# Order of two GpSimd steps in a fused transformer block: head-norm power ahead of weight centring

**Profiler page.** The page is one execution under the profiler, slowest core; times in us unless marked ns, Lnnn a source line. Parts: engine busy times, 40 slices in busy tenths (PEclk is TensorE's granted clock), DMA queues, the critical chain, the costliest instruction groups (busy, mean ns, idle before and its releaser), DMA issues.

```text
span 2653.5 us, 42010 instructions
## 1 busy us (share of the span) xinstructions
PE 2618.0 (99%) x15820; PEld 1318.7 (50%) x15820; DVE 1646.9 (62%) x2677; ACT 1467.7 (55%) x2174; POOL 469.0 (18%) x339
## 2 busy tenths in 40 slices
PE   6999999999999999999999999999999999999999
PEld 3444444444444444444444333365757575666657
DVE  7788887788888788888888512344343535353421
ACT  4787787777777788888788786412121211111110
POOL 2432332222222222222222000110101010010100
PEclk9999999999999999999999999999999999999999
DMA  7513311133332133233333322402020211202000
GB/s 234 95 36 79 79 36 34 46 74 72 69 74 49 46 74 76 72 83 77 77 84 80 111 74 80 157 15 96 13 84 25 72 60 37 72 24 84 13 19 19
DMA packets 257862, 179.10 MB, mean 67 GB/s; under 512 B 172745, under 2 KB 211087, under 8 KB 256953
## 3 DMA queue, kind: packets, MB, share of 16 engines
q1 hardware_dynamic: 257370, 176.37, 25.1%
q10 hardware_dynamic: 288, 0.04, 0.0%
HBM read 96.49 MB, written 41.06 MB: 52 GB/s over the span
## 4 chain that ended last, share of the span: by engine, by line
PE 95%; DVE 1%; DMA 1%; SPq 1%; ACT 1%; issue 1%; POOL 0%; DVEq 0%; ACTq 0%
PE at_ps L1864 19%; PE at_ps L1200 18%; PE at_ps L1183 18%; PE at_ps L1890 14%; PE at_ps L1237 11%; PE at_ps L1211 8%; PE at_ps L1220 4%; PE at_ps L1883 1%; PE at_ps L1826 1%; PE at_ps L1843 1%; DMA ml_held<-head_rden 1%; PE at_ps L1918 0%; PE at_ps L1261 0%; DMA st_wm_first<-in_L_cond_b_mod 0%; PE at_ps L219 0%
## 5 line engine op out<-in xcount | busy, mean ns | idle before, releaser
L755 ACT ACTIVATE at_p<-at_ps 128x1024 f32<-128x1024 f32 x1024 | 1040.0, 1029 | 332.2 <-PE at_ps L1183 327.4
L1200 PE MATMUL at_ps<-at_p,at_v 128*37 128x512 f32 x2304 | 590.3, 592 | 0.0
L935 DVE TENSOR_TENSOR at_rest_of_p<-at_p,at_pr 128x1024 bf16<-128x1024 f32 x448 | 553.0, 1234 | 15.4
L623 POOL TENSOR_TENSOR at_tssq<-at_tssq,power 128x8 f32<-128x8 f32 x112 | 276.6, 2470 | 880.3 <-DVE at_tssq L899 879.7
L1864 PE MATMUL at_ps<-ml_w2s,ml_hid 128*128 128x288 f16 x3348 | 414.9, 286 | 0.0
L1890 PE MATMUL at_ps<-ml_xhi,ml_w 128*128 128x512 f16 x1296 | 381.9, 379 | 0.0
L1864 PEld LDWEIGHTS at_ps<-ml_w2s,ml_hid 128*128 128x128 f16 x3348 | 327.5, 98 | 82.0
L1211 PE MATMUL at_ps<-at_pr,at_vr 128*101 128x512 f32 x896 | 365.1, 489 | 1.3 <-DVE at_pr L927 1.2
L927 DVE CAST at_pr<-at_p 128x1024 fp32r<-128x1024 f32 x448 | 314.6, 702 | 80.8 <-ACT at_p L755 78.5
L1183 PE MATMUL at_ps<-at_qk_even 109*64 109x512 f16 (+1 forms) x1536 | 308.7, 382 | 3.7 <-DMA at_qk_even<-at_stk 1.9
L1183 PE MATMUL at_ps<-at_qk_odd 109*64 109x512 f16 (+1 forms) x1658 | 308.7, 381 | 0.0
(11 more groups left out here) (189 smaller groups left out, 2282.2 us busy)
## 6 DMA issues: line engine op xcount, KB each, us to landing
head_sums<-at_oT SPq DMA_DIRECT2D x256, 72.0 KB
ml_held<-head_sums SPq DMA_DIRECT2D x64, 256.0 KB
at_xy<-in_L_cond_w SPq DMA_DIRECT2D x34, 288.0 KB
w_halves<-at_wq SPq DMA_DIRECT2D x68, 144.0 KB
at_xy<-in_x SPq DMA_DIRECT2D x32, 288.0 KB, 2.9
ml_x<-in_x SPq DMA_DIRECT2D x8, 1152.0 KB, 5.5
out<-ml_x SPq DMA_DIRECT2D x7, 1152.0 KB, 4.5
ml_held<-head_rden SPq DMA_DIRECT2D x24, 216.0 KB
```

The costliest lines, as they stand in the source:

```text
L623: pool.tensor_tensor(tssq[:, 1, :], tssq[:, 1, :], keep.power[:, 0:QK], ALU.pow).then_inc(t_rstd, 1)
L755: act.activation(p[:, s % NP, :], ps[:, 2 * (s % 2):2 * (s % 2) + 2, :].rearrange("p a n -> p (a n)"), ACT.Exp).then_inc(exp_done, 1)
L935: nc.vector.tensor_tensor(rest_of_p[:, n % NL, :], p[:, s % NP, :], pr[:, n % NZ, :].bitcast(F32), ALU.subtract).then_inc(low_p_ready, 1)
L1200: last = nc.tensor.matmul(acc[a * HP:a * HP + RW, bank_of(U)], v32[:, (G % 2) * NT + 2 * s + a, h, :], p[:, s % NP, a * CH:(a + 1) * CH], ...
```

**Timings so far.**

| | before |
|---|---|
| time, median of 3 runs | 2655.33 us (2653.53 to 2655.83) |
| profiled execution: time, span | 2655.33 us, 2653.5 us |
| granted TensorE clock, mean | 0.997 |
| TensorE busy | 2618.0 us (99%) |
| TensorE weight load busy | 1318.7 us (50%) |
| VectorE busy | 1646.9 us (62%) |
| ScalarE busy | 1467.7 us (55%) |
| GpSimd busy | 469.0 us (18%) |
| chain that ended last, TensorE's share | 95% |
| one attention unit (start to start of `high_word` in two successive units) | 12.46 us |

**Computes.**

```python
mod = jax.nn.swish(c) @ w_mod + b_mod
sh_msa, sc_msa, g_msa, sh_mlp, sc_mlp, g_mlp = jnp.split(mod, 6, axis=1)
xn = _ln(x) * (1 + sc_msa[:, None, :]) + sh_msa[:, None, :]
qkv = xn @ w_qkv + b_qkv
...
q = _ln(q, g_q)
k = _ln(k, g_k)
attn = jax.nn.softmax(jnp.einsum('bhqd,bhkd->bhqk', q, k) * HD ** (-0.5), axis=-1)
o = jnp.einsum('bhqk,bhkd->bhqd', attn, v)
o = o.transpose(0, 2, 1, 3).reshape(B, N, H) @ w_proj + b_proj
x = x + g_msa[:, None, :] * o
xn2 = _ln(x) * (1 + sc_mlp[:, None, :]) + sh_mlp[:, None, :]
h = jax.nn.gelu(xn2 @ w1 + b1, approximate=True)
x = x + g_mlp[:, None, :] * (h @ w2 + b2)
```

**Change tried.** In the GpSimd program, inside the loop over units, `tile_power(U + 1)` is issued ahead of `centre_word` instead of behind it. GpSimd's own instructions stay the same in number and size. Only units that have both, units 1 to 6 of groups 0 and 1, get another order.

```diff
                 if u % NCH == NCH - 1 and U + 1 < SPLIT_UNITS:
                     head(U // NCH + 1)
+                if U + 1 < TILES:
+                    tile_power(U + 1)
                 if start.slice_at(G, u):
                     start.centre_word(pool, *start.slice_at(G, u))
-                if U + 1 < TILES:
-                    tile_power(U + 1)
                 if G == GROUPS - 1:
                     rest.gpsimd_early(pool, u)
```

**After the run.** Slower: a run takes 1.1% more time than it did.

| | before | after |
|---|---|---|
| time, median | 2655.32 us (2653.53 to 2655.83) | 2684.51 us (2684.31 to 2687.15) |
| ratio after / before, 95% interval | | 1.0113 [1.0096, 1.0131] |
| span of the profiled execution | 2653.5 us | 2682.4 us |
| TensorE busy, 112 to 220 us | 108.00 us | 96.67 us |
| TensorE busy, 320 to 420 us | 100.00 us | 88.32 us |

The change costs 29 us. The time is lost in the two stretches in which weights are centred; between them, from 220 to 320 us, TensorE is busy 100.00 us in both kernels.

The account below looks back on a forecast made before the run. The prediction took TensorE, through attention, to bound the kernel. It added 0.95 us for each of 12 units and 0.5 for four slices, 11.4 + 2 = 13 us, to 2655.3 us, giving 2668 us, between 2660 and 2677.

Parts of the forecast that it names:

- TensorE bounds these units and its lost time stays lost: Attention units: TensorE is busy without a gap, so each microsecond it stands still is lost for good; delay elsewhere costs nothing.
- the power comes no earlier for being moved: GpSimd: the tile's power waits for VectorE's sum until 137.94 us in any case, so moving it ahead gains nothing.
- The path through power, mean and subtraction on GpSimd: GpSimd: next instruction 2.10 us after the power, then 0.33 + 0.67 us; slice centred at about 141.0 instead of 133.6.
- the 13 us: Whole forecast cost: 0.95 us for each of 12 units plus 0.5 for four slices, 11.4 + 2 us.
- The stall behind a cut of one instruction: TensorE before the scores of step 3: exp delayed 2.3 us against 1.5 us of slack, so about 0.8 us stall.
- about 1 us of lateness stays in the next sum: Next tile's square and sum keep about 1 us of lateness, delaying next power and centring; 0.95 us for each of 12 units.
- a cut of two instructions costs 0.5 us more: ScalarE's cut: four slices are cut by two instructions, each costing 0.5 us more, 2 us in all.
- The strongest other way: Slack of 1.5 us before step 3's scores absorbs the delay; time stays at 2655.3 us; chance 0.07 for within 0.2%.

**Why the prediction was wrong.**

**Main cause of the outcome.** In each attention unit (one head with one chunk of 512 queries, eight steps of scores, exp and sums) ScalarE takes its work in order, and it cuts the centred weight slice into its high half right behind the exp of step 0. With GpSimd's centring behind the power, ScalarE stands there, 4.05 us in most units in place of none, the exp of step 1 is late, the scores of step 3 wait for it, and TensorE, which had no gap, stands 1.6 to 2.5 us in each of the twelve changed units. Shown by moving ScalarE's cut two exps later (and VectorE's low half one step later) with GpSimd left in the changed order: the kernel took 2655.58 us, 1.0008 [0.9998, 1.0017] of the kernel before.

**That TensorE bounds these units and its lost time stays lost: right.** TensorE's waits for the exp are 23.0 us in the twelve units and the time grew by 29. In the kernel before it was busy 108.00 of 108.00 us in the first stretch.

**That the power comes no earlier for being moved: right.** It still starts 0.08 us behind VectorE's sum, after 9.73 us of idle time.

**The path through power, mean and subtraction on GpSimd, put at 2.10 + 0.33 + 0.67 = 3.10 us: this step failed.** It measured 4.59 us. In the prediction's own sum the 1.49 us more in each of 12 units would turn the 13 us into 31. The 2.10 was read from a cast behind a power; the mean step starts 2.60 to 2.62 us after the power, in every unit. The 0.25 of the mean step was read at a moment when VectorE was between long instructions; behind the power it lies on VectorE's subtraction of two SBUF tiles:

```profile
141.47 1.23 DVE L935 TENSOR_TENSOR at_rest_of_p<-at_p,at_pr 128x1024 bf16<-128x1024 f32 x1
```

The mean step starts at 141.56, 0.09 us after it, and ends 0.09 us after it, 1.23 us long; so it is in all twelve units. That such a neighbour lengthens both steps with no power just ahead of them can be seen in the kernel before, in its first centring:

```profile
120.51 0.69 DVE L927 CAST at_pr<-at_p 128x1024 fp32r<-128x1024 f32 x1
120.67 0.64 POOL L311 TENSOR_SCALAR st_lone_mean<-st_lone 128x8 f32<-128x8 f32 x1 [7.65 <-DVE st_lone L304]
121.24 1.23 DVE L935 TENSOR_TENSOR at_rest_of_p<-at_p,at_pr 128x1024 bf16<-128x1024 f32 x1
121.39 1.60 POOL L313 TENSOR_TENSOR st_later<-st_later,st_lone_mean 128x288 f32<-128x288 f32 x1
```

There the mean step lasts 0.64 us and the subtraction 1.60, and each ends only after the VectorE instruction that began ahead of it.

With the mean step put back ahead of the power and only the subtraction behind it, the path measured 2.99 us, close to the 3.10, TensorE waited 5.3 us, and the kernel took 2659.35 us against 2653.49. The stall behind a cut of one instruction, forecast at about 0.8 us, was 0.22. So of the 29 us, some 23 hang on the 1.6 us by which the path is longer (29.2 less 5.9, each against its own runs of the kernel before). Slack makes it so steep: a path of 2.99 us leaves a stall of 0.22 us behind a cut of one instruction, a path of 4.59 leaves 1.79.

The Trainium skill, "SBUF — State Buffer", section "Who interferes with whom", has a VectorE instruction with two SBUF inputs contend with a GpSimd instruction that reads SBUF, over a shared read interface that is an exclusive lock, and the order of issue decide which of the two is blocked. The rows agree: GpSimd's mean step lasts until VectorE's end (1.23 against 0.25 us), and where GpSimd's subtraction came first, VectorE's instruction lasted 1.57 instead of 1.23 us.

**That about 1 us of lateness stays in the next sum and is paid in each unit (0.95 us): wrong in direction.** This step made the price of a 3.10 us path too high, and hid part of the other error. With a path of 2.99 us the kernel lost 5.9 us, not 13. A unit grew from 12.46 to 12.74 us, by 0.28, and from 12.46 to 14.33 in the changed kernel. The sum of the next tile comes sooner in its unit than before, as GpSimd's subtraction no longer falls on a VectorE cast ahead of it: that cast took 1.19 us in the kernel before and 0.69 in the changed one, and from its start to the power's start it is 4.97 and 4.47 us, while the cast itself starts 3.51 and 3.71 us after the scores of step 3. In the units' own rows the scores of step 3 start 3.98 us after the power before, 4.56 with a path of 2.99 (later by 0.58, unit longer by 0.28) and 6.15 with the change (later by 2.17, unit longer by 1.87). In both cases 0.30 us are given back.

**That a cut of two instructions costs 0.5 us more: right in sign, somewhat low.** The stalls behind it are 2.16, 2.18, 2.17 and 2.51 us, against 1.79 behind a cut of one; that is 0.4 and, once, 0.7. With only every other slice moved it is 2.3 against 1.6, and with the mean step put back ahead 0.92 to 1.08 against 0.22, so 0.7 to 0.9.

**The clock: left out of the sum.** Waits of 23.0 us do not make 29. In four places of the two stretches the granted clock falls to its lower level, each time close behind one of these stalls, and the kernel before has none there (0.51 from 174 to 177 us, 0.58 from 192 to 195, 0.83 over 400 to 410, 0.76 over 418 to 425). One unit so hit lasted 15.67 us against 14.32 at full clock, 1.35 us more; four of them, taken at that, are 5.4 us by this estimate, and 23.0 + 5.4 = 28.4. That is a reading of the rows; no run held the stalls and took the fall of the clock away, and it is good to a microsecond or two only: with every other slice moved, 11.3 us of waits and two falls would make 14.0 us, and 12.2 were measured. Over the whole profiled execution TensorE is idle 60.5 us in place of 35.5 and busy 2621.9 in place of 2618.0; the 3.9 us are net, as for one the kernel before has a fall of its own elsewhere (0.64 from 1741 to 1744 us) that the changed one has not. With the stalls at 0.22 to 1.1 us the clock stayed at 1.00 in both stretches. The Trainium skill, "TensorE: Matmul & The Clock Gate", section "Part 1: The HAM clock gate", calls this no scaling of voltage but a gate that opens with activity and closes without it, with two levels; that fits 0.51 close behind a stall and 1.00 from 180 to 189 us.

**Range and chances.** Slower was right, given as 0.90. The range of 2660 to 2677 us ended 7.5 us short of 2684.51. The strongest other way, that the slack of 1.5 us absorbs the delay, did not come about: the exp of step 1 ended about 6.1 us after the power's start, where the scores of step 3 had begun 3.98 us after it.

**What to carry to other kernels.**

When a step is moved behind another on an idle engine, price it at its new moment: look which instruction of the engine that shares its reads runs there, and take the duration from a row under the same neighbour, not from the old place. Then ask where its consumer stands in an in-order queue; moved behind two more exps, the same late result cost nothing clear of the noise. The trace of the kernel before already had one such row, the mean step at 0.64 us and the subtraction at 1.60. And once TensorE stands 2 us or so at a time, look at the granted clock as well as at the waits.

**What the runs showed of the hardware.**

- A GpSimd instruction on 8 elements per partition took 0.24 us alone and 1.23 us beside VectorE's 1.23 us subtraction of two SBUF tiles; in these rows the one that started second was the one held (VectorE 1.57 instead of 1.23 us when GpSimd was 0.41 us ahead, its cast 1.19 instead of 0.69 us when GpSimd's subtraction fell on its start).
- Behind a power of 2.52 us, a cast and a subtraction start 2.10 us after its start and the mean step (a tensor by a constant) 2.60 us after it. What makes this difference of 0.5 us, no run separates; it decides who comes first in the collision.
- TensorE's granted clock went from 1.00 to its lower level (0.50 from 420 to 423 us) behind four of the twelve stalls, those of 1.80, 2.16, 2.51 and 2.17 us, and stayed at 1.00 behind one of 2.18 us and the seven others of 1.6 to 1.8. With every other slice moved it fell behind both stalls of 2.3 us and behind none of the four of 1.6 to 1.9; with stalls up to 1.1 us it stayed at 1.00. Near 100 us, ahead of the changed units, it was 0.63 behind a wait of 1.57 us in that run and 1.00 behind one of 1.55 us in the kernel before. So the length of one stall alone does not tell whether the clock falls.
